# Attention with packed V projections: 64 output columns for each parity of heads instead of 128 with zeros

### What does this kernel compute?

```python
def _L0_xattn_ref(q, k, v, wq_w, wq_b, wk_w, wk_b, wv_w, wv_b, wo_w, wo_b):
    wq = (q @ wq_w.T + wq_b).reshape(b, t, H, DH)
    wk = (k @ wk_w.T + wk_b).reshape(b, t, H, DH)
    wv = (v @ wv_w.T + wv_b).reshape(b, t, H, DH)
    scores = jnp.einsum('bthd,bshd->bhts', wq, wk) / jnp.sqrt(jnp.float32(DH))
    probs = jax.nn.softmax(scores, axis=-1)
    attn = jnp.einsum('bhts,bshd->bthd', probs, wv)
    return attn.reshape(b, t, d) @ wo_w.T + wo_b

x = x + jnp.tanh(g_xattn[0]) * _L0_xattn_ref(_layernorm(x), ctx, ctx, ...)
x = x + jnp.tanh(g_ffn[0]) * _L0_ffn_ref(_layernorm(x), ...)      # 8 experts, top 2
x = x + jnp.tanh(g_xattn[1]) * _L1_xattn_ref(_layernorm(x), ctx, ...)
x = x + jnp.tanh(g_ffn[1]) * _L1_ffn_ref(_layernorm(x), ...)      # 8 experts, top 2
```

### Which lines change?

`wv_eo` holds only the 64 columns of one parity of heads for each parity. A matmul then yields 64 columns, and bank 5 is used to column 255. VectorE puts the even heads (rows 0 to 63) and the odd heads (rows 64 to 127) into Vb with a copy each. GpSimd sets all of Vb to zero at the start, in place of `wv_eo`, and VectorE waits for that before it writes the counting columns.

```diff
-        wv_eo = sb("wv_eo", [P, 2, D])
+        wv_eo = sb("wv_eo", [P, 2, D // 2])
...
-            nc.gpsimd.memset(wv_eo[:], 0.0).then_inc(fill, 1)
+            nc.gpsimd.memset(Vb[:], 0.0).then_inc(fill, 1)
...
+            v.wait_ge(fill, 11)
             for s in range(2):
                 last = nc.vector.tensor_copy(Vb[:, s, :, :, 16:18], ...
...
             for e in range(2):
-                last = nc.vector.tensor_copy(wv_eo[:, e, :].rearrange("p (h e d) -> p h e d", e=2, d=DH)[:, :, e, :],
+                last = nc.vector.tensor_copy(wv_eo[:, e, :].rearrange("p (h d) -> p h d", d=DH),
                                              wv_s[:].rearrange("p (h e d) -> p h e d", e=2, d=DH)[:, :, e, :])
...
             def a_vs(u, s):
                 v.wait_ge(S("a_v"), u + 1)
-                nc.vector.tensor_copy(Vb[:, s, :, :, 0:16],
-                                      bank[5][:].rearrange("p (b h d) -> p b h d", b=4, d=16)).then_inc(S("a_vs"), 1)
+                for e in range(2):
+                    rows = slice(L * e, L * (e + 1))
+                    last = nc.vector.tensor_copy(Vb[rows, s, :, :, DH * e:DH * (e + 1)],
+                                                 bank[5][rows, 0:2 * P].rearrange("p (b h d) -> p b h d", b=4, d=DH))
+                last.then_inc(S("a_vs"), 1)
...
                 for b in range(4):
                     for e in range(2):
-                        last = mm(bank[5][L * e:L * (e + 1), P * b:P * (b + 1)], cT[:, s, L * b:L * (b + 1)],
+                        last = mm(bank[5][L * e:L * (e + 1), L * b:L * (b + 1)], cT[:, s, L * b:L * (b + 1)],
                                   wv_eo[:, e, :], start=True, stop=True)
```

### Where does the old version spend its time?

One profiled execution on the slowest core, in us unless ns is written; L12 is line 12 of the kernel. 1 busy time (PEld: TensorE's weight loads), 2 busy tenths in 40 slices (PEclk: granted clock), 3 DMA queues, 4 the chain that ended last, 5 costly groups with the idle time before them and its releaser, 6 DMA issues. The chain is left out here.

```text
span 502.9 us, 14460 instructions
## 1 busy us (share of the span) xinstructions
PE 460.3 (92%) x4462; PEld 373.9 (74%) x4462; DVE 387.8 (77%) x1684; ACT 300.9 (60%) x752; POOL 231.4 (46%) x320
## 2 busy tenths in 40 slices
PE   2478999999999999889999999989999999899997
PEld 1246877777777787677887887768888877777996
DVE  4557789999899878767688568767799986677973
ACT  2377877777777775455555665475535556453653
POOL 2322155666666445547300377543687871314420
PEclk9999999999999999999999999999999999999999
DMA  8801011111111110146664344220100221000011
GB/s 232 323 12 54 14 33 34 42 37 37 37 37 33 35 53 24 44 131 187 183 178 140 106 134 118 78 68 18 27 22 22 57 71 33 11 1 1 1 43 43
DMA packets 44126, 34.60 MB, mean 69 GB/s; under 512 B 5922, under 2 KB 40098, under 8 KB 43812
## 3 DMA queue, kind: packets, MB, share of 16 engines
q1 hardware_dynamic: 28884, 20.02, 13.1%
q0 software_dynamic: 4384, 8.93, 6.3%
q10 hardware_dynamic: 10800, 4.92, 3.5%
HBM read 21.85 MB, written 11.99 MB: 67 GB/s over the span
## 5 line engine op out<-in xcount | busy, mean ns | idle before, releaser
L473 POOL DMA_INDIRECT sent<-xr,rowu x60 | 59.0, 984 | 62.2 <-DVE rowu L1038 48.1
L489 POOL DMA_INDIRECT yg<-done,gidx x64 | 65.4, 1021 | 31.5 <-issue 15.6
L1257 DVE TENSOR_TENSOR act<-sil,bank 128x256 f32<-128x256 f32 x71 | 29.8, 420 | 26.8 <-ACT sil L693 25.7
L927 DVE TENSOR_REDUCE mx<-bank 128x8 f32<-128x512 f32 x64 | 41.1, 682 | 10.3 <-PE bank L1691 9.9
L455 POOL TENSOR_TENSOR ve<-mv,half 128x4 f32<-128x4 f32 (+1 forms) x40 | 8.8, 221 | 85.9 <-DVE mv L851 83.2
L693 ACT ACTIVATE sil<-bank 128x256 f32<-128x256 f32 x71 | 27.2, 383 | 35.3 <-PE bank L1864 34.4
L1880 PE MATMUL bank<-f0w_s,aT 128*128 x284 | 44.4, 279 | 0.8 <-DVE yb L1263 0.8
L634 ACT ACTIVATE Pr<-bank 128x512 f32<-128x512 f32 x64 | 34.7, 597 | 14.3 <-PE bank L1705 14.3
L640 ACT ACTIVATE PT<-bank 128x512 f32<-128x512 f32 x64 | 37.2, 609 | 4.5 <-PE bank L1654 4.1
L1691 PE MATMUL bank<-QK 64*64 64x256 f32 x512 | 36.7, 404 | 2.9 <-ACT QK L624 2.9
L1880 PEld LDWEIGHTS bank<-f0w_s,aT 128*128 128x128 f32 x284 | 37.2, 191 | 1.9 <-issue 1.2
(11 more groups left out here) (254 smaller groups left out, 1287.7 us busy)
## 6 DMA issues: line engine op xcount, KB each, us to landing
xb<-sent SPq DMA_DIRECT2D x71, 64.0 KB
done<-yb ACTq DMA_DIRECT2D x71, 64.0 KB
cT<-ctx_t_dram SPq DMA_DIRECT2D x16, 128.0 KB
f0w_s<-f_w_dram SPq DMA_DIRECT2D x1, 2048.0 KB, 10.5
Pr<-ctx_t_dram SPq DMA_DIRECT2D x8, 256.0 KB
QK<-ctx_tok_dram SPq DMA_DIRECT2D x8, 256.0 KB
out_dram<-xs SPq DMA_DIRECT2D x8, 256.0 KB, 2.3
xs<-x_dram SPq DMA_DIRECT2D x2, 512.0 KB, 6.8
```

Source lines behind the costliest of these rows:

```text
L473: nc.gpsimd.indirect_dma_start(sent, bass.IndirectOffsetOnAxis(ap=rowu[:, s, 2 * k + c:2 * k + c + 1], axis=0), rows[:, c, :], None).then_ ...
L489: nc.gpsimd.indirect_dma_start(yg[:, s, j, :], None, done[0:NG1 * P, :] if u < UG else done, bass.IndirectOffsetOnAxis(ap=gidx[:, s, j:j + ...
L927: nc.vector.tensor_reduce(mx[:, g, :], bank[SC_BANK[g]][:].rearrange("p (m k) -> p m k", k=L), AX, ALU.max).then_inc(S("a_max"), 1)
```

### How fast was the old version?

| What | Value |
|---|---|
| median of three runs (lowest to highest) | 508.64 us (506.07 to 509.48) |
| the profiled execution's own time | 504.81 us |
| its span in the profile | 502.9 us |
| PE busy | 460.3 us, 92%, 4462 instructions |
| DVE busy | 387.8 us, 77%, 1684 instructions |
| ACT busy | 300.9 us, 60%, 752 instructions |
| POOL busy | 231.4 us, 46%, 320 instructions |
| V projection on PE | L1671, 29.6 to 199.0 us, 256 instructions |
| copy of V on DVE | L922, 32.6 to 200.0 us, 16 instructions |

### What was expected?

The prediction took VectorE to set the pace of the steady attention turns. About +1.3 us there and about -1 us in the first three turns sum to +0.3 us, forecast as 508.8 us, range 504 to 512.5.

### Faster or slower?

New time over old: 1.0073, so slower.

| What | Before | Changed |
|---|---|---|
| median of 16 runs (lowest to highest) | 506.19 us (504.82 to 509.48) | 510.26 us (508.44 to 512.73) |
| the profiled execution's own time | 504.81 us | 509.71 us |
| its span | 502.9 us | 507.7 us |
| its mean granted TensorE clock | 1.0 | 0.987 |
| PE busy / DVE busy | 460.3 / 387.8 us | 459.9 / 389.4 us |

The ratio is 1.0073, with an interval of 1.0056 to 1.009: slower by 0.7%, about 3.7 us (the two medians lie 4.1 us apart).

What follows compares the result with a forecast made beforehand.

Steps and rivals of the forecast that it cites:

- TensorE's saving of 0.5 us a turn buys nothing in a steady turn: Attention stage, V projection: half the columns save TensorE about 0.5 us a turn, which only lengthens its wait for VectorE.
- Two copies hold VectorE 0.70 us, 0.1 us a turn more: Attention stage, copy of V: two 256-element copies take about 0.70 us where one of 512 held VectorE 0.60 us.
- the overlap of 0.07 us: Copy of V on VectorE: the next instruction starts 0.07 us before a copy ends, assumed for both short copies too.
- Over 13 steady turns about +1.3 us, since VectorE sets the pace: Attention stage, some 13 steady turns: 0.1 us more a turn on VectorE, the pacing engine, adds about 1.3 us.
- In the first three turns TensorE may bound, and about 1 us comes back: First three attention turns, VectorE without routing work: up to 0.5 us a turn comes back, about -1 us together.

### Why the prediction's range held, and where its steps failed

The forecast was "within 1%, near 508.8 us, range 504 to 512.5", and 510.26 us lies inside. But it expected a change too small to measure (+0.3 us), and a slowdown of 0.7% (interval 0.56 to 0.9%) was measured. That the forecast stands 1.5 us from the result is luck: it set out from a median of three runs, 508.64 us, and 16 runs put the kernel before at 506.19. From there its sum would have given 506.5 us, 3.8 us too little. (From 508.64 the sum gives 508.9, not 508.8.)

**The main cause.** By the estimate below, more than half of the slowdown is TensorE's clock, lowered behind waits that the change made longer; the rest is time of VectorE's second copy, less what the shorter matmuls gave back. While the pipeline fills, in the turns of the first two units, TensorE waits for VectorE's split of the maxima. Its own work ahead of that point became 0.41 us shorter and VectorE's 0.28 us longer, so both ends of the wait moved apart: from 1.58 and 1.34 us to 2.29 and 2.05 us. Right behind the second wait the granted clock fell to 0.5 for 3.4 us (a spell), and the four matmul instructions of the projections took 2.14 us where they took 1.19. Over all runs the mean clock was 0.988, against 0.996 for the kernel before. Adding six matmuls whose result nothing reads, some 1.3 us of TensorE work, in each of these two waits brought the changed kernel from 1.0073 back to 1.0004; the same matmuls in the kernel before did nothing (1.0001). That is the experiment that ties the loss to the waits.

**How it splits.** A fit over the 126 runs of the kernel before, the changed one and six variants, with a level for each kernel and one price for a spell, gives 0.92 +- 0.06 us a spell (spells counted from each run's mean clock). The kernel before had 1.2 a run, the changed one 3.7: an estimate of 2.3 us for the 2.5 more. The fit leaves the changed kernel 1.8 +- 0.3 us above the kernel before; with both waits filled it leaves 0.5 +- 0.3 us. Compared without any spell, the 9 runs of the changed kernel with one or both waits filled have a median of 506.0 us, and the 17 such runs of the kernel before 505.1 us. So the change's own work costs 0.9 to 1.8 us by these readings, and 2.3 to 2.8 us go with the clock. The parts of the change split in the same way. The two copies alone (ratio 1.0070) cost 1.9 +- 0.35 us by themselves and 1.4 more spells. The shorter matmuls alone (ratio 1.0016) gave 1.1 +- 0.3 us back, and 2.1 more spells, 1.9 us, took it away again.

**What speaks against the clock alone.** One more copy for VectorE in the first two turns of the kernel before made the same waits 2.17 and 1.95 us and cost 0.80%, 4.1 us. The copies themselves take 1.2 us and its 1.3 more spells another 1.2 us by the fit; the remaining 1.7 us are not explained.

**"TensorE's saving of 0.5 us a turn buys nothing in a steady turn."** Partly right. The projection became 0.41 us shorter, not 0.5. In the first eight routed turns nothing came of it (92.0 us before, 92.1 with the matmuls changed alone). In the last units it did come through: in a profile with the clock at 1.0 throughout (the changed kernel with one wait filled) that stretch took 70.9 us, against 71.6. The prediction had taken one turn for all.

**"Two copies hold VectorE 0.70 us, 0.1 us a turn more."** The term was mis-sized: 0.88 us from the first copy to the next instruction against 0.60, so +0.28. Each copy of 256 elements took 0.42 us as forecast. What failed is the overlap of 0.07 us that the prediction gave to each: the pair took 0.85 us, and the maxima started 0.03 us after it had ended. No run shows why the overlap went. The Trainium skill (VectorE: DVE Perf Modes, section "The TRN2 errata") gives a copy out of PSUM a fixed 120 cycles beside one for each element, which by an estimate makes 0.66 us for 512 elements and 0.39 us for 256; the traces have 0.68 and 0.42, so its rule of a fixed part holds here, and two short copies pay it twice.

**"Over 13 steady turns about +1.3 us, since VectorE sets the pace."** The sum came out near this, by another way. Eight turns took 93.2 us in place of 92.0, +1.2, wherever the two copies were in, which is 0.15 us a turn and not 0.28. VectorE's queue isn't what sets the length of these turns. In the turn that the prediction read, TensorE hardly waited for the split either: its matmuls ahead of the transpose end at 148.40 us, 0.06 us before it starts. Its two-element subtraction `dif` doesn't end before an operation of GpSimd does. Timeline of the kernel before, then of the changed one, from one `dif` to the next, with the last matmul of the ranking between them:

```profile
138.84 0.88 DVE L975 TENSOR_TENSOR dif<-top 128x2 f32<-128x2 f32 x1
...
143.18 0.17 PE L1766 MATMUL bank<-chosen,onb 128*128 128x8 bf16 x1
...
149.85 1.31 DVE L975 TENSOR_TENSOR dif<-top 128x2 f32<-128x2 f32 x1
149.85 1.28 POOL L498 TENSOR_TENSOR f0w_s<-f0w_s,f0w_h  x1
...
151.08 0.08 DVE L977 MATCH_VALUE_LOAD idx<-top,lg 128x8 f32 x1
```
```profile
140.95 0.74 DVE L979 TENSOR_TENSOR dif<-top 128x2 f32<-128x2 f32 x1
...
145.29 0.17 PE L1770 MATMUL bank<-chosen,onb 128*128 128x8 bf16 x1
...
151.97 1.28 POOL L498 TENSOR_TENSOR f0w_s<-f0w_s,f0w_h  x1
...
152.38 0.90 DVE L979 TENSOR_TENSOR dif<-top 128x2 f32<-128x2 f32 x1
...
153.19 0.20 POOL L455 TENSOR_TENSOR ve<-mv,half 128x2 f32<-128x2 f32 x1
153.20 0.08 DVE L981 MATCH_VALUE_LOAD idx<-top,lg 128x8 f32 x1
```

GpSimd's operation stands at the end of a train that starts with this turn's row numbers, which need the ranking and lie ahead of the copies. From the start of the last ranking matmul to the end of `dif` both kernels take 8.0 us (143.18 to 151.16, 145.29 to 153.28). So in this stretch the copies are absorbed: `dif` only waits less, 1.31 us became 0.90. Where no GpSimd operation stands in the way `dif` takes 0.16 us. What grew is the stretch from the end of `dif` to the last ranking matmul: in the turns after 94 us it is 3.46 or 3.47 us before, and by turns 3.47 and 3.60 or 3.61 in the changed kernel. In the longer ones TensorE also transposes the maxima later, 2.95 us behind the end of `dif` (141.69 to 144.64) in place of 2.81 (139.72 to 142.53). This is read from the two timelines; no run took GpSimd's operation away. The Trainium skill (SBUF — State Buffer, section "Who interferes with whom") says that a VectorE operation with two inputs in SBUF contends with a GpSimd operation that reads SBUF, and calls the shared port pair an exclusive lock. These rows agree.

**"In the first three turns TensorE may bound, and about 1 us comes back."** This step failed, and with it the mechanism that mattered. There TensorE also waits for VectorE: between 30 and 50 us it waited 2.9 us for the split before and 4.3 us after. Without a spell the stretch from the first V projection to the first `dif` took 29.4 us in place of 29.6; with the spell it took 31.0. What the prediction called "a longer wait that buys nothing" costs something as soon as the clock falls behind it.

**What stays open.** Why spells came at 207, 344 and 460 us as well, in code that the change leaves alone. One near 207 us is in six of the eight profiles, also in both with filled waits, so it isn't tied to the early waits. Those at 344 us came only where one had come at 35 to 50 us, and with both waits filled the mean clock of all runs is back at that of the kernel before. No run shows the link. Nor is it shown why the part behind the attention stage took 280.8 us at a full clock where it took 280.1.

### What carries over to other kernels?

When TensorE is relieved ahead of a point where it waits for another engine, look at the wait that grows, above all in the turns that fill or drain a pipeline: the matmuls behind it may run at half clock. Compare the mean granted clock over several runs, since the one profile of the kernel before, at 1.0, hid that other runs of it went down to 0.987. Splitting an instruction costs its fixed part once more, even if each half covers half of the elements, and an overlap with the next instruction can go with it. A stall on another engine's operation can hide such a cost in part of a turn, so find the loop that sets the turn before pricing a term.

### What did the runs show of the hardware?

A wait of TensorE of 2 us was followed, at once or 1 us later, by 3.4 us at 1.2 GHz: behind waits of 1.99, 2.05 and 1.95 us (the last two after one of 2.29 and one of 2.17 us a turn earlier). In the kernel before it was not so behind 1.58 and 1.34 us, and with the two copies alone not behind 1.88 and 1.64 us in the one run profiled. With the wait of 2.28 us in the first unit's turn left and the next one filled, five of twelve runs had no fall at all. The same program is thus run at different clocks: the changed kernel had 0.983 to 0.99 in its 16 runs, and with one wait filled 0.98 to 1.0, with times from 505.5 to 513.6 us. The Trainium skill (TensorE: Matmul & The Clock Gate, section "What's actually happening") says that the gate that follows the engine's activity has only two states, 1.2 and 2.4 GHz; in all eight traces the granted clock was 1.0 or 0.5 and nothing between.

Each copy from PSUM took 0.42 us for 64 partitions by 256 elements in the changed kernel; an operation of 128 partitions by 256 elements that reads a bank took the same 0.42 us in the kernel before.
